# A decoder layer on eight cores: B and C projected with the weights stationary, another choice of unsplit units, and the router's logits from the uncentred stream

**Profiler page.** One profiled execution on the slowest core, in us unless ns is written; L12 is line 12 of the kernel. 1 busy time (PEld: TensorE's weight loads), 2 busy tenths in 40 slices (PEclk: granted clock), 3 DMA queues, 4 the chain that ended last, 5 costly groups with the idle time before them and its releaser, 6 DMA issues.

```text
span 423.5 us, 6462 instructions; the slowest of 8 cores (417.8 to 423.5 us)
## 1 busy us (share of the span) xinstructions
PE 397.5 (94%) x2320; PEld 299.7 (71%) x2320; DVE 357.8 (84%) x530; ACT 332.9 (79%) x430; POOL 85.1 (20%) x75
## 2 busy tenths in 40 slices
PE   3879899989999999999999999999999999996996
PEld 3736667758776877687767776787678767885774
DVE  3346988979998999999999999999999999992442
ACT  1427689899998999897989798979899999726421
POOL 1011007112610161015100610061007000210100
PEclk9997999999999999999999999999999999999889
DMA  7999999999999999999989999999999998695001
GB/s 161 318 318 330 323 340 320 333 331 328 327 326 330 316 337 329 296 319 323 330 300 293 330 331 333 279 334 337 340 279 309 342 337 277 161 238 195 1 0 45
DMA packets 18130, 120.66 MB, mean 285 GB/s; under 512 B 2541, under 2 KB 3262, under 8 KB 4021
## 3 DMA queue, kind: packets, MB, share of 16 engines
q1 hardware_dynamic: 17202, 118.83, 87.0%
q0 software_dynamic: 896, 1.41, 1.4%
HBM read 119.59 MB, written 0.63 MB: 284 GB/s over the span
## 4 chain that ended last, share of the span: by engine, by line
PE 72%; DMA 19%; DVE 3%; ACT 2%; SPq 1%; issue 1%; POOL 1%; DVEq 0%; POOLq 0%; ACTq 0%
PE proj L402 32%; DMA raw<-in_w 19%; PE acc L445 18%; PE proj L413 7%; PE y_ps L532 3%; PE t_pre L383 2%; PE acc L777 2%; PE t_mix L507 2%; PE y_ps L383 1%; PE seg_ps L518 1%; SPq L283 1%; PE y_ps L738 1%; POOL small L320 1%; DVE w_lo L1165 1%; DVE w_lo L1169 1%
## 5 line engine op out<-in xcount | busy, mean ns | idle before, releaser
L1169 DVE TENSOR_TENSOR w_lo<-raw,w_hi 128x2048 fp32r<-128x2048 f32 x61 | 140.9, 2339 | 8.0 <-ACT w_hi L812 8.0
L812 ACT CAST w_hi<-raw 128x2048 fp32r<-128x2048 f32 x61 | 116.2, 1931 | 10.4 <-DMA raw<-in_w 10.3
L402 PE MATMUL proj<-w_hi,h_hi 128*112 128x512 f32 (+1 forms) x272 | 107.1, 394 | 5.7 <-DVE w_lo L1169 5.7
L402 PE MATMUL proj<-w_lo,h_hi 128*112 128x512 f32 (+1 forms) x272 | 101.8, 374 | 0.0
L402 PE MATMUL proj<-w_hi,h_lo 128*112 128x512 f32 (+1 forms) x272 | 101.5, 373 | 0.0
L363 POOL TENSOR_TENSOR skip<-hid,rows 112x512 f32<-112x512 f32 x16 | 57.2, 3574 | 169.1 <-ACT hid L860 169.0
L1165 DVE SCALAR_TENSOR_TENSOR w_lo<-raw,gnw,w_hi 128x1024 fp32r<-128x1024 f32 x64 | 78.2, 1277 | 0.1
L806 ACT ACTIVATE w_hi<-raw,gnw 128x1024 fp32r<-128x1024 f32 x64 | 69.7, 1153 | 1.1 <-DMA raw<-in_w 1.1
L1271 DVE SCALAR_TENSOR_TENSOR conv<-t_pre,par,conv 128x111 f32<-128x111 f32 (+2 forms) x240 | 59.5, 321 | 4.6 <-ACT conv L846 4.4
L402 PEld LDWEIGHTS proj<-w_hi,h_hi 128*112 128x112 f32 x272 | 47.9, 176 | 19.9 <-issue 7.4
L402 PEld LDWEIGHTS proj<-w_lo,h_hi 128*112 128x112 f32 x272 | 47.8, 176 | 12.6
(11 more groups left out here) (193 smaller groups left out, 480.8 us busy)
## 6 DMA issues: line engine op xcount, KB each, us to landing
raw<-in_w SPq DMA_DIRECT2D x108, 1024.0 KB, 16.0
raw<-in_ctx_t SPq DMA_DIRECT2D x1, 1504.0 KB, 11.0
raw<-in_ctx_n SPq DMA_DIRECT2D x1, 1500.0 KB
raw<-in_w SPq DMA_DIRECT2D x1, 512.0 KB, 10.0
decay<-in_x SPq DMA_DIRECT2D x1, 448.0 KB, 4.1
hid<-in_norm_w SPq DMA_DIRECT2D x1, 448.0 KB, 7.3
hid<-in_ffn_bias POOLq DMA_DIRECT2D x1, 448.0 KB, 12.1
seg_r<-in_seg_r POOLq DMA_DIRECT2D x1, 444.5 KB, 9.5
```

The source lines that it names most:

```text
L402: mm = pe.matmul(dst, l[:, k, :], w(u)[:, cols(j)], start=first and j == 0 and n == 0, stop=last and j == len(k_tiles) - 1 and n == 2)
L812: nc.scalar.copy(hi_of(u)[:], raw_slot(u)).then_inc(hi_done, 1)
L1169: tt(lo_of(u)[:], raw_slot(u), hi_of(u)[:].bitcast(F32), ALU.subtract).then_inc(lo_done, 1)
```

**Timings so far.**

| What | Value |
|---|---|
| Time, median of 2 runs | 432.58 us (424.39 to 440.77) |
| Profiled execution: time, span of its slowest core | 425.28 us, 423.5 us |
| PE busy | 397.5 us (94%) |
| DVE busy | 357.8 us (84%) |
| ACT busy | 332.9 us (79%) |
| POOL busy | 85.1 us (20%) |
| DMA moved | 120.66 MB, mean 285 GB/s |
| Chain that ended last: PE, DMA | 72%, 19% |
| Load of norm_w | 448.0 KB, 7.3 us to landing |
| Load of seg_r | 444.5 KB, 9.5 us to landing |

**Computes.**

```python
x = x + mamba(layernorm(x), ...)          # 8 groups, 128 heads of 64, conv of 4 taps
x = x + xattn(layernorm(x), ctx)          # a = q @ ctx.T; softmax; @ ctx
x = x + ffn(layernorm(x), ...)

# mamba(x)
h = x * rsqrt(mean(x * x) + EPS) * norm_w
proj = einsum('bsd,od->bso', h, in_proj_w)          # gate 8192, hid 8192, B 1024, C 1024, dt 128
hBC = silu(causal_conv(hBC, conv_w, conv_b))        # channel by channel along the tokens
y = ((C @ B.T) * decay) @ (hid * dt) + Dp * hid      # per head, B and C per group
y = rmsnorm_per_group(y * silu(gate)) * gnorm_w
out = x + y @ out_proj_w.T

# ffn(x)
routing = softmax(x @ gate_w.T)                      # 8 experts
in_scale, out_scale = routing @ in_channel_scale, routing @ out_channel_scale
out = (x * in_scale) @ sign(weight).T * out_scale + bias
```

**Modification.** The B/C unit of each group is multiplied in plain fp32 with its weights as the stationary side, which gives it with channels on the partitions, straight into the bank that the convolution reads; its eviction and its two transposes go. Units of slot 0 are now whole in all groups, and the last gate unit only in the first two. The lists of all engines are put in a new order around that, and `proj` banks are shared out anew. At the head, x comes in two halves, and norm_w comes as one row set and multiplies after the transpose. Of `seg_r` one block is loaded, and GpSimd copies it to the others. At the tail, the signs of FFN unit 1 come behind the exponential; the stream is transposed before the mean is known, the logits are corrected with the sum of the router's weights, and the centring is done on the transposed stream.

```diff
-WARM_LN1, WARM_SOFTMAX, WARM_LN2, WARM_LOGITS, WARM_ROUTE = 18, 6, 7, 4, 1
+WARM_LN1, WARM_SOFTMAX, WARM_LN2, WARM_LOGITS, WARM_ROUTE = 14, 6, 1, 4, 1
-WARM_START = 7
-WARM_Z = 3
+WARM_START = 5
+WARM_Z = 1
-    return set(range(WHOLE_FIRST)) | {unit_of(g, FIRST_OUT - 1) for g in range(G)}
+    return set(range(WHOLE_FIRST)) | {unit_of(g, 0) for g in range(G)} | {unit_of(g, FIRST_OUT - 1) for g in range(2)}
...
-            sp.dma_start(early, x_d).then_inc(x_in, 16)
+            for h in range(2):
+                sp.dma_start(half(early, h), half(x_d, h)).then_inc([x_in, x_second][h], 16)
-            sp.dma_start(norm_w[:], nw_d).then_inc(norm_in, 16)
+            sp.dma_start(norm_row, nw_d[0:1, :].rearrange("o (k p) -> (o k) p", k=KD)).then_inc(norm_in, 16)
...
-            for dst, src in ((seg_r[:], seg_r0), (seg_l[:], seg_l0), ...
+            for dst, src in ((seg_r[:, 0:1, :], seg_r0[:, 0:1, :]), (seg_l[:], seg_l0), ...
+            pool.wait_ge(segc_in, 48)
+            nc.gpsimd.tensor_copy(seg_r[:, 1:BLOCKS, :], seg_r[:, 0:1, :].broadcast_to([SEGK, BLOCKS - 1, HB * S])).then_inc(seg_spread, 1)
...
+            def project_turned(g):
+                u = unit_of(g, 0)
+                pe.wait_ge(w_in[u % RAW], 16 * (u // RAW + 1))
+                if g:
+                    pe.wait_ge(conv_acc, (CONV - 1) * CPG * g)
+                lo, hi = batch(0)
+                for t in range(hi - lo):
+                    for k in range(KD):
+                        col = (k * (hi - lo) + t) * P
+                        mm = pe.matmul(turned(t_pre)[:, t, :], raw_slot(u)[:, col:col + P], h_all[:, k, :],
+                                       start=(k == 0), stop=(k == KD - 1))
+                mm.then_inc(unit_done, 1)
...
                 elif i == 0:
-                    free_proj(g, 0)
-                    project(u, 1 + 5 * g, 2 * P, range(KD))
+                    project_turned(g)
...
             for g in range(3, G - 1):            # TensorE's list
                 seg(g - 1, 0)
                 slot(g, 0)
-                slot(g, 1)
                 back(g - 1, 1)
                 seg(g - 1, 1)
-                turn_pre(g, 0)
+                slot(g, 1)
+                seg(g - 1, 2)
                 slot(g, 2)
-                seg(g - 1, 2)
                 slot(g, 3)
+                y_product(g - 1, 0)
                 seg(g - 1, 3)
-                y_product(g - 1, 0)
...
+            def spread_mean():
+                pe.wait_ge(mean_diag, 1)
+                pe.wait_ge(gate_sum_done, 1)
+                pe.matmul(mean_row, ones[0:S, :], diag_mean, start=True, stop=True).then_inc(mean_mm, 1)
...
+            turn_quarter(0)
+            turn_quarter(1)
+            turn_quarter(2)
             keep_warm(proj[1], WARM_LN2)
-            turn_stream(z_turned, tail_ln, 12)
+            turn_quarter(3)
             keep_warm(proj[1], WARM_Z)
-            pe.wait_ge(z_copied, 2)
             for k in range(KD):
+                if k in (0, 4, 6):
+                    pe.wait_ge(z_copied, {0: 1, 4: 2, 6: 3}[k])
+                if k == 6:
+                    spread_mean()
                 mm = pe.matmul(proj[0][0:S, 0:LOGIT_COLS], stream_t[:, k, :], gate_w[:, k * NE:k * NE + LOGIT_COLS],
                                start=(k == 0), stop=(k == KD - 1))
...
             split_hi(N_MIX)                       # ScalarE, the attention
-            split_hi(N_MIX + 1)
             act.wait_ge(mx_done, 2)
...
             nc.scalar.copy(prob_t.rearrange("p c i -> p (c i)"), proj[1][0:LC, 0:CK * S]).then_inc(pt_copied, 1)
+            split_hi(N_MIX + 1)
             split_hi(N_MIX + 2)
             split_hi(N_MIX + 3)
...
-                    tt(half(h_tok, h), half(y, h), half(norm_w, h), ALU.mult).then_inc(ln_step, 1)
+            def weigh(h):
+                v.wait_ge(h_turned, h + 1)
+                v.wait_ge(norm_copied, 1)
+                t = slice(h * TPH, (h + 1) * TPH)
+                tt(h_all[:, t, :], turned([t_pre, t_mix][h]), norm_t[:, t].unsqueeze(2).broadcast_to([P, TPH, S]), ALU.mult)\
+                    .then_inc(h_copied, 1)
...
-            centre(base, 6, [(q * QUARTER, (q + 1) * QUARTER) for q in range(4)], add_attention)
+            for q in range(4):
+                add_attention(q)
+                nc.vector.bn_stats(stats[:, q, :], quarter(base, q)).then_inc(tail_ln, 1)
+            nc.vector.bn_aggr(small[:, 0:2], ...).then_inc(tail_ln, 1)
+            ts(diag_mean, ident[0:S, 0:S], small[:, 0:1], None, ALU.mult).then_inc(mean_diag, 1)
+            ts(minus_mean, small[:, 0:1], -1.0, None, ALU.mult).then_inc(lg_own, 1)
+            centre_half(0)
             v.wait_ge(lg_mm, 1)
+            stt(logits, gate_sum, minus_mean, proj[0][0:S, 0:NE], ALU.mult, ALU.add).then_inc(lg_own, 1)
```

More of the change, by code:

```diff
@@ L140, in build @@
         stats = sb("stats", [S, 4, 6])
-        small = sb("small", [S, 40])
+        small = sb("small", [S, 56])
+        ones = sb("ones", [P, P])
         cs_f = y_rows[:, 0:2 * S].rearrange("p (n i) -> p n i", n=2)
@@ L261, in y_bank @@
             return y_ps if g < G - 1 else t_pre
-        norm_w, h_tok = hid, skip
+        norm_row, norm_t = hid[0:KD, 0:P], sb("norm_t", [P, KD])
         da, ln_dt, soft = (gate[:, n * HEADS:(n + 1) * HEADS] for n in (1, 2, 3))
-        stream_t = conv[:, 0:KD, :]
+        stream_t, centred = conv[:, 0:KD, :], h_all[:]
+        gate_sum, minus_mean, logits = small[:, 40:40 + NE], small[:, 48:49], small[:, 32:32 + NE]
+        diag_mean, mean_row = y[:, 0:S], acc[0][:, P:P + S]
         prob = gate[:, 0:LK]
@@ L477, in slot @@
                     if q % 2 == 0:
-                        free_proj(g, 1 + q // 2)
-                    project(u, 2 + 5 * g + q // 2, HALF, range(KD // 2) if q % 2 == 0 else range(KD // 2, KD))
+                        free_proj(g, q // 2)
+                    project(u, 1 + q // 2, HALF, range(KD // 2) if q % 2 == 0 else range(KD // 2, KD))
             def turn_pre(g, e):
                 lo, hi = batch(e)
[L484 to L488, removed]
+                pe.wait_ge(evicted, 2 * g + e)
+                pe.wait_ge(conv_acc, (CONV - 1) * (CPG * g + lo))
+                src = pre[e - 1]
                 turn(t_pre, lambda t: src[:, t * P:(t + 1) * P], hi - lo, S, S).then_inc(pre_turned, 1)
@@ L595, in _ @@
             slot(1, 7)
+            turn_pre(1, 2)
+            seg(1, 0)
+            turn_y(0, 0)
             cb(1)
-            turn_pre(1, 2)
-            turn_y(0, 0)
             slot(1, 8)
@@ L706, in out_scales, with sum_gate, turn_quarter @@
                 pe.matmul(proj[h][0:S, :], route_t, half(scales[1], h), start=True, stop=True).then_inc(os_mm, 1)
[L708 to L712, removed]
+            def sum_gate():
+                pe.wait_ge(segc_in, 48)
+                pe.wait_ge(ones_set, 1)
+                pe.wait_ge(x1_done, 1)
+                for k in range(KD):
+                    mm = pe.matmul(acc[0][0:S, 0:NE], ones[:, 0:S], gate_w[:, k * NE:(k + 1) * NE],
+                                   start=(k == 0), stop=(k == KD - 1))
+                mm.then_inc(gate_sum_mm, 1)
+            def turn_quarter(q):
+                pe.wait_ge(x2_done, q + 1)
+                turn([t_pre, t_pre, acc[1], y_ps][q], lambda t: base[:, (2 * q + t) * P:(2 * q + t + 1) * P], 2, S, S, 2 * (q == 1))\
+                    .then_inc(z_turned, 1)
+            def spread_mean():
+                pe.wait_ge(mean_diag, 1)
+                pe.wait_ge(gate_sum_done, 1)
+                pe.matmul(mean_row, ones[0:S, :], diag_mean, start=True, stop=True).then_inc(mean_mm, 1)
+            sum_gate()
             keep_warm(y_ps, WARM_LN1)
@@ L877, in gate_silu @@
                     act.wait_ge(sq_done, 2 * (g - 1) + h + 1)
-                nc.scalar.activation(half(gate, h), proj[(4 + 5 * g + h) % 2][0:S, :], ACT.Silu).then_inc(gated, 1)
+                nc.scalar.activation(half(gate, h), proj[(1 + h) % 2][0:S, :], ACT.Silu).then_inc(gated, 1)
             def square(g, h):
@@ L959, in _ @@
             gate_silu(0, 1)
+            decay_exp(0, 0)
             slot(0, 7)
-            decay_exp(0, 0)
             slot(0, 8)
-            evict(1, 0)
+            hid_evict(0, 0)
+            tap0(1, 0)
             decay_exp(0, 1)
-            hid_evict(0, 0)
             slot(1, 0)
+            decay_exp(0, 2)
             hid_evict(0, 1)
             evict(1, 1)
-            tap0(1, 0)
-            decay_exp(0, 2)
             slot(1, 1)
+            decay_exp(0, 3)
             slot(1, 2)
-            decay_exp(0, 3)
+            evict(1, 2)
+            tap0(1, 1)
+            slot(1, 3)
             square(0, 0)
             silu(1, 0)
-            slot(1, 3)
-            evict(1, 2)
-            tap0(1, 1)
             slot(1, 4)
@@ L982, in _ @@
             norm(0, 0)
+            norm(0, 1)
             silu(1, 1)
-            norm(0, 1)
             y_high(0, 0)
+            decay_exp(1, 0)
```

(134 more changed lines are left out.)

183 lines of the change are left out of this document (85 added, 98 removed).

**Forecast.** TensorE's own work was taken to bound the middle, with VectorE and the DMA engines nearly full; 4.0 + 2 + 1.4 + 2.5 = 10 us off 425.3 gave 415.5 us, range 408 to 423.

**Outcome.** The kernel now needs 2.2% less time.

| | before | after |
|---|---|---|
| Median of all runs beside each other | 439.28 us (424.08 to 466.56, 10 runs) | 415.95 us (414.03 to 434.15, 12 runs) |
| Ratio | | 0.978, 95% interval 0.9751 to 0.9808 |
| Profiled execution: time, span of its slowest core | 425.28, 423.5 us | 415.59, 413.8 us |
| Spans of the eight cores, median | 420.8 us | 411.75 us |

Both medians hold executions in which some cores ran at a lower clock; the ratio and the two profiled executions are of runs without that. The kernel became 2.2% faster, 9.7 us from profile to profile.

The account below looks back on a forecast made before the run.

Parts of the forecast that it names:

- the middle: Stretch where TensorE is busy all the time: only its own work counts, B and C a draw, the gate gives 4.0 us.
- the head: Kernel start: norm weights no longer arrive as 448 KB (1.4 us), three quarters of seg_r's load go (1 us); 2 counted.
- the exponential: Tail: it waited behind a 1.91 us sign begun 0.5 us before the maximum was ready; 1.4 us come free.
- the logits: Tail: logits and transposes run before the mean is known, centring leaves the path, correction and small matmul added; 2.5 us.
- B and C: Each group: turned unit, 32 records, 3.04 us, against about 2.84 plus about 0.19 for two transposes; a draw.
- The gate: Last gate unit, split: 2.77 us for 3.44, six groups give 4.0, group 0 about 0.5; 4.0 of 4.5 counted.
- The rival: VectorE and ScalarE, nearly full and reordered, make TensorE wait 1.5 us in eight groups; 427 us, no separate chance given.

**Why the prediction came out as it did.**

The forecast was 415.5 us, 10 us off 425.3, and the measured median is 415.95. Set against the first median given for the kernel before, 432.58 us, the ratio of 0.978 makes 423.1 us, just above the range that ended at 423; the sum had been started from the profiled execution, and the range didn't allow for the other base. More to the point, the step that failed is the price of the B/C unit, and with it the whole gain of the middle: 4.0 us were forecast there and 0.7 came. That the total still fits, 9.9 us forecast (rounded to 10) and 9.7 found, is luck: the head, the exponential and a clock that stood in no term gave 3.8 us more than forecast, and the middle and the logits 4.0 less.

**The main cause.** The kernel became faster in its tail and in its head, not in its middle. Of the 9.7 us between the two profiled executions, 6.1 lie in the tail. First, 2.7 us: ScalarE's exponential for the attention no longer stands behind a sign of 1.91 us that waits for its weights (1.4 us late) and a table load of 1.28 us. Second, 1.6 us: TensorE therefore no longer idles 3.2 us there, keeps the clock at 2.4 GHz, and does the attention's matmuls in 5.1 in place of 6.7 us. Third, 1.8 us: the logits start on the uncentred stream. Some 2.9 us more come ahead of the fourth group, and 0.7 in all from there to the attention.

**B and C: called a draw, and it was a loss.** The step was to price the B/C unit with its weights stationary at 32 records of 0.095 us, 3.04 in all, after two records of the product of C and B, 0.19 us, and against 3.03 us for the old unit with its two transposes. It takes 3.56 us, 0.111 a record. The two records had 112 stationary columns, the B/C unit has 128. With half of its moving columns the unit still took 3.51 us, so it isn't the moving side that sets the pace. In the traces plain fp32 records with 112 stationary columns follow each other after 98 ns, whether 8 or 48 columns move, and those with 128 after 111 to 112 ns, whether 56 or 112 move. So the step goes with the stationary block, whose loads are busy 192 ns each in the B/C unit and overlap; that the load itself is what takes the time fits all of these rows, but no run changed the block's width alone. The Trainium skill, "TensorE: Matmul & The Clock Gate", section "LDWEIGHTS (loading the stationary operand)", puts a load at P / 1.2 ns with P the block's columns, 107 ns for 128 and 93 ns for 112: the trace agrees within 5 ns, with 111 to 112 and 98.

**The gate: right in itself, eaten by B and C.** The last gate unit of six groups was split again, and 0.67 us was counted for each. The split unit takes 2.80 us in place of 3.44. But the group's period only went from 42.88 to 42.80 us, since what stands for B and C rose from 3.03 us, two transposes included, to 3.56: 0.53 more, against 0.64 less at the gate unit. By that seven groups give no more than 0.6 us. That TensorE's work and nothing else is paid for there was right: with the gate unit unsplit in all groups of the kernel after, a group was 0.74 us longer at equal clock, with TensorE busy throughout.

**The rival, engines in a new order that make TensorE wait, did not come.** It was priced at 1.5 us of waiting in each of eight groups. From 105 to 375 us TensorE's waits in the kernel after add up to 0.5 to 1.7 us on each core.

**The head: 2 us forecast, 2.9 found.** The forecast counted the bytes that no longer arrive, 448 KB of norm weights and three quarters of `seg_r`. With these 0.8 MB put back, group 1 began 2.4 us later, which is the bytes at 330 GB/s. The second group also lost waits: from 60 to 105 us TensorE was busy 42.07 us before and 45.00 after on the slowest cores, 43.3 and 45.0 as medians of the eight. How the two share the 2.9 us isn't settled.

**The exponential: 1.4 us forecast, 2.7 found.** The step counted the 1.4 us by which the sign of 1.91 us outlasted the maximum, and overlooked the table load that follows it in the same chain. The new order also puts the last decay exponential behind the last gate SiLU, so that the table is in place when the tail begins: the last load is at 354.67 us, inside the last group. Neither alone shows the whole: with the load put back and the sign behind, the load hid in the wait and cost nothing; with a transfer made late and the sign ahead, the wait grew by 1.8 to 3.5 us without any load. Late sign and load together, one behind the other, made the 2.7 us; that is read from the two traces, as no run put both back at once. The Trainium skill, "ScalarE: Activation LUTs", section "What ACT_TABLE_LOAD costs", has 1283 ns for the load, and the trace shows 1.28 us; it adds a drain of 1380 ns, and in the trace of the kernel before the sign, the load and the exponential follow each other within 0.02 us, so here the measurement decides.

**The clock of the attention: not in the sum at all, 1.6 us.** With the transfer made late and the sign put back ahead, the attention took 6.7 to 8.1 us on the four cores of the die at the full clock, and with 27 idle matmuls over the wait 5.0 to 5.1. The profile before had shown it: 2.90 us for a bank of six records where the last bank of the same size took 1.31.

**The logits: 2.5 us forecast, 1.8 found.** The stream is transposed before its mean is known and the logits are corrected afterwards. The transposes, copies, the mean's product and the correction are more steps than the sum had, each of 0.2 to 0.5 us. This is read from the trace of the kernel after; no run undid this part alone.

**What to carry to other kernels.**

Price an fp32 matmul with few moving columns by rows with the same number of stationary columns and with different numbers of moving ones, and take the step from start to start: 16 records of the logits took 1.79 us, which looks like 0.112 each, but it holds the whole 0.26 us of the last record, and their step is 0.098. Where the step doesn't change with the moving columns, putting the weights on the stationary side has to pay for every block of them, here 3.56 us against 2.84 plus 0.19 for two transposes. An operation that waits for a transfer should not stand ahead of one that the critical path needs, nor with a table load between the two; how much that costs depends on what lands first, and on a chip with a lower granted clock it cost nothing. A wait that TensorE idles through has a second price behind it, in the matmuls at the lower clock, which ends up in another line of the profile.

**What the hardware showed that was not expected.**

Plain fp32 records with a stationary block of 128 columns follow each other after 111 to 112 ns with 112 moving columns and with 56; with a block of 112 columns it is 98 ns with 48 moving columns and with 8.

Idle TensorE of 2.10, 2.22 and 2.75 us ahead of the attention was followed by the lower clock on some cores, while after 2.27 and 2.38 us two others kept the upper one.

The chips of the experiments granted TensorE less in the same program, on all eight cores in two jobs and on one die in the third. On core 0 of the kernel with the sign put back the granted clock is 1.00 in some stretches of a group and 0.81 in others (from 219 to 233 us), 0.94 over the group, which took 44.6 us in place of 42.80. There the sign ahead of the exponential cost nothing, where in the first profile of the kernel before it and the table load behind it were worth 2.7 us.
